# Sums of weights in the six-tile groups: four quarters of 192 columns on all four column tiles of TensorE instead of three of 256

**Profiler page.** The page is one execution under the profiler, slowest core; times in us unless marked ns, Lnnn a source line. Parts: engine busy times, 40 slices in busy tenths (PEclk is TensorE's granted clock), DMA queues, the critical chain, the costliest instruction groups (busy, mean ns, idle before and its releaser), DMA issues.

```text
span 302.2 us, 8288 instructions
## 1 busy us (share of the span) xinstructions
PE 266.6 (88%) x3510; PEld 138.2 (46%) x3510; DVE 251.8 (83%) x384; ACT 234.2 (78%) x349; POOL 45.1 (15%) x55
## 2 busy tenths in 40 slices
PE   2737999899899999989999999899999789998950
PEld 1224667566555545544444444344443335433520
DVE  2791699977978979787899998889999998999824
ACT  1433598897888797987998969989978798967950
POOL 8322222121121111211111110000003000001201
PEclk9965999999999999999999999999999999999995
DMA  6999999999999999999999900000000000000010
GB/s 171 184 103 103 104 105 105 105 105 105 106 105 105 105 105 106 103 117 106 105 103 105 98 7 26 2 2 4 0 2 2 0 37 2 0 3 2 0 37 26
DMA packets 35636, 20.48 MB, mean 68 GB/s; under 512 B 1872, under 2 KB 34960, under 8 KB 35472
## 3 DMA queue, kind: packets, MB, share of 16 engines
q0 software_dynamic: 33936, 16.78, 67.1%
q1 hardware_dynamic: 1664, 3.18, 3.2%
HBM read 69.24 MB, written 1.05 MB: 233 GB/s over the span
## 4 chain that ended last, share of the span: by engine, by line
PE 53%; issue 19%; DVE 10%; ACT 8%; DMA 6%; POOL 2%; POOLq 1%; DVEq 0%; ACTq 0%
PE acc L899 24%; PE acc L902 11%; PE pairs L848 8%; DMA raw<-adj_dram 6%; PE hist L864 4%; DVE xm L657 4%; ACT wts L407 4%; DVE wts L664 3%; ACT mask L394 1%; DVE ent_part L751 1%; POOL raw L335 1%; PE acc L827 1%; PE misc L876 1%; PE acc L914 1%; POOL rstd L344 1%
## 5 line engine op out<-in xcount | busy, mean ns | idle before, releaser
L664 DVE SCALAR_TENSOR_TENSOR wts<-pb,q_bend,xm 128x768 f32<-128x768 f32 (+2 forms) x160 | 167.3, 1068 | 19.8 <-PE acc L902 18.9
L407 ACT ACTIVATE wts<-wts,q_bias,unit 128x768 f32<-128x768 f32 (+2 forms) x160 | 165.6, 1071 | 21.5 <-DVE wts L664 20.6
L899 PE MATMUL acc<-wts,ent_sb 128*32 128x384 f32 (+2 forms) x1280 | 156.7, 512 | 7.5 <-ACT wsum_sb L459 4.2
L902 PE MATMUL acc<-wts,onesf 128*32 128x256 f32 (+1 forms) x1152 | 98.9, 355 | 0.0
L902 PEld LDWEIGHTS acc<-wts,onesf 128*32 128x32 f32 x1152 | 44.4, 110 | 67.4 <-issue 61.1
L899 PEld LDWEIGHTS acc<-wts,ent_sb 128*32 128x32 f32 x1280 | 42.8, 109 | 31.9 <-ACT wts L407 12.3
L394 ACT COPY mask<-pairs 128x384 int32<-128x384 int32 (+2 forms) x80 | 36.5, 501 | 23.8 <-PE pairs L848 23.6
L335 POOL DMA_DIRECT2D raw<-adj_dram x40 | 33.3, 835 | 129.0 <-PE pairs L848 128.2
L657 DVE TENSOR_TENSOR xm<-mask,drow 128x768 uint16<-128x768 uint16 (+2 forms) x80 | 46.3, 578 | 1.4 <-ACT drow L449 1.3
L848 PE MATMUL pairs<-ident,raw 128*128 128x128 bf16 x512 | 37.9, 227 | 8.1 <-DMA raw<-adj_dram 8.1
L848 PEld LDWEIGHTS pairs<-ident,raw 128*128 128x128 bf16 x512 | 30.3, 101 | 21.9 <-issue 12.3
(11 more groups left out here) (129 smaller groups left out, 127.2 us busy)
## 6 DMA issues: line engine op xcount, KB each, us to landing
raw<-adj_dram POOLq DMA_DIRECT2D x16, 512.0 KB, 35.3
raw<-adj_dram POOLq DMA_DIRECT2D x16, 384.0 KB, 24.2
raw<-adj_dram POOLq DMA_DIRECT2D x7, 256.0 KB, 15.5
ent_nat<-ent_blocks_dram SPq DMA_DIRECT2D x1, 1024.0 KB, 5.1
x_sb<-x_dram SPq DMA_DIRECT2D x2, 256.0 KB, 9.0
out_dram<-y SPq DMA_DIRECT2D x2, 256.0 KB, 2.0
x_sb<-x_dram SPq DMA_DIRECT2D x2, 192.0 KB, 9.0
out_dram<-y SPq DMA_DIRECT2D x2, 192.0 KB, 1.9
```

Source lines behind the costliest of these rows:

```text
L407: act.activation(part, part, ACT.Exp, bias=q_bias[:, b:b + 1], scale=unit[:, :]).then_inc(w_done, 1)
L664: dve.scalar_tensor_tensor(wts[:, i % SLOTS, 0:n], pb[:, P * TILE0[g]:P * TILE0[g] + n], q_bend[:, b:b + 1], half_of(xm[:, i // 2 % (XS // ...
L899: pe.matmul(acc[0][to:to + Q, 0:n], ent_sb[:, b, Q * f:Q * f + Q], part[:, n * k:n * k + n], start=(b == 0), stop=(b == NB - 1))
L902: ins = pe.matmul(acc[1][Q * k:Q * k + Q, 0:P * m], onesf[:, 0:Q], part[:, P * t:P * t + P * m], start=(b == 0), stop=(b == NB - 1))
```

**Starting point.**

| | before |
|---|---|
| median of three runs | 306.16 us |
| the profiled execution | 304.23 us |
| its span in the trace | 302.2 us |
| TensorE busy | 266.6 us, 88% |
| VectorE busy | 251.8 us, 83% |
| ScalarE busy | 234.2 us, 78% |
| GpSimd busy | 45.1 us, 15% |

**Reference program.**

```python
Wh = item_embs @ W                      # item_embs is x
We = entity_embs @ W
scores = (Wh @ a1)[:, None] + (We @ a2)[None, :]
e = jnp.where(scores > 0, scores, ALPHA * scores)      # ALPHA = 0.2
e = jnp.where(adj > 0, e, NEG_BIG)
attention = jax.nn.softmax(e, axis=1)
h_prime = attention @ entity_embs + item_embs
out = _layernorm(x + jax.nn.elu(h_prime), axis=-1)
```

**Modification.** Where a group has six tiles, its 768 columns of weights are summed in four quarters of 192 columns, one on each column tile, in place of three of 256. A quarter is then one and a half tiles. The rows of the other groups are as they were. What goes with it: the copies of the sums (ScalarE's for group 1, VectorE's for group 4) take 128 partitions of 192 columns in place of 96 of 256; `add_none` has two matmuls of 192 columns for each half in place of one of 256 and one of 128; and `turn_sums` has four matmuls in place of two, two of them with 64 of the 128 columns as weights, and the reciprocal reads them in another order.

```diff
--- before.py
+++ after.py
@@ -270,6 +270,15 @@
 
             return [(k, t, min(fourth(g), SIZES[g] - t)) for k, t in enumerate(range(0, SIZES[g], fourth(g)))]
 
+        def sum_cols(g):
+
+            return P * SIZES[g] // QUADS if SIZES[g] % QUADS == 2 and SIZES[g] > 2 else P * fourth(g)
+
+        def sum_parts(g):
+
+            w = sum_cols(g)
+            return [(k, at, min(w, P * SIZES[g] - at)) for k, at in enumerate(range(0, P * SIZES[g], w))]
+
         def features_at(g, t):
             at = P * (t % half(g)) + F * (t // half(g))
             return slice(at, at + F)
@@ -300,6 +309,10 @@
 
             return plan[s] if s >= 0 else GROUP_PAIRS
 
+        def split(g):
+
+            return sum_cols(g) % P > 0
+
         def slot(j):
             return j % (RING // 2)
 
@@ -453,10 +466,10 @@
                 if g:
                     act.wait_ge(turn_back_mm, g)
                 act.wait_ge(spread_mm, min(g + 2, NG))
-                rows_of_sums = Q * len(fourths(g))
+                rows_of_sums = Q * len(sum_parts(g))
                 features_taken = act.activation(acc_sb[:, 0:P * half(g)], acc[0][:, 0:P * half(g)], ACT.Copy)
                 if g + 1 < NG:
-                    act.activation(wsum_sb[0:rows_of_sums, 0:P * fourth(g)], acc[1][0:rows_of_sums, 0:P * fourth(g)],
+                    act.activation(wsum_sb[0:rows_of_sums, 0:sum_cols(g)], acc[1][0:rows_of_sums, 0:sum_cols(g)],
                                    ACT.Copy).then_inc(acc_free, 1)
                 else:
                     features_taken.then_inc(acc_free, 1)
@@ -679,8 +692,12 @@
                 k, c, n = len(fourths(g)), fourth(g), SIZES[g]
                 order = lambda a: a.rearrange("p (k c) -> p k c", c=c)
                 dve.wait_ge(turn_sums_mm, g + 1)
-                dve.reciprocal(order(total[:, 0:n]), sums[:, 0:QUADS * c].rearrange("p (c k) -> p k c", k=QUADS)[:, 0:k, :]
-                               ).then_inc(sums_taken, 1)
+                if split(g):
+                    dve.reciprocal(total[:, 0:n].rearrange("p (h r) -> p h r", h=2),
+                                   sums[:, 0:n].rearrange("p (r h) -> p h r", h=2)).then_inc(sums_taken, 1)
+                else:
+                    dve.reciprocal(order(total[:, 0:n]), sums[:, 0:QUADS * c].rearrange("p (c k) -> p k c", k=QUADS)[:, 0:k, :]
+                                   ).then_inc(sums_taken, 1)
 
             def finish(g, part):
                 n = SIZES[g]
@@ -718,12 +735,12 @@
             def finish_last():
 
                 g = NG - 1
-                n, sums = SIZES[g], Q * len(fourths(g))
+                n, sums = SIZES[g], Q * len(sum_parts(g))
                 y_g, e_g, x_gr = y[:, 0:n, :], e[:, 0:n, :], x_sb[:, TILE0[g]:TILE0[g] + n, :]
                 pos = wts[:, 0, 0:n * F].rearrange("p (t f) -> p t f", f=F)
                 dve.wait_ge(w_used, STEPS)
                 dve.wait_ge(turn_sums_mm, g)
-                dve.tensor_copy(wsum_sb[0:sums, 0:P * fourth(g)], acc[1][0:sums, 0:P * fourth(g)]).then_inc(last_wsum, 1)
+                dve.tensor_copy(wsum_sb[0:sums, 0:sum_cols(g)], acc[1][0:sums, 0:sum_cols(g)]).then_inc(last_wsum, 1)
                 for part in (0, 1):
                     finish(g, part)
                 dve.wait_ge(att_done, NG)
@@ -898,8 +915,8 @@
                         to = F * k + Q * f
                         pe.matmul(acc[0][to:to + Q, 0:n], ent_sb[:, b, Q * f:Q * f + Q], part[:, n * k:n * k + n],
                                   start=(b == 0), stop=(b == NB - 1))
-                for k, t, m in fourths(g):
-                    ins = pe.matmul(acc[1][Q * k:Q * k + Q, 0:P * m], onesf[:, 0:Q], part[:, P * t:P * t + P * m],
+                for k, at, m in sum_parts(g):
+                    ins = pe.matmul(acc[1][Q * k:Q * k + Q, 0:m], onesf[:, 0:Q], part[:, at:at + m],
                                     start=(b == 0), stop=(b == NB - 1))
                 ins.then_inc(w_used, 1)
 
@@ -912,12 +929,10 @@
                 for f in range(2):
                     to = F * k + Q * f
                     pe.matmul(acc[0][to:to + Q, 0:n], ent_part[:, Q * f:Q * f + Q], none_half(g), start=False, stop=False)
-                for q, t, m in fourths(g):
-                    t0, t1 = max(t, half(g) * k), min(t + m, half(g) * (k + 1))
-                    if t0 < t1:
-                        at = P * (t0 - half(g) * k)
-                        ins = pe.matmul(acc[1][Q * q:Q * q + Q, P * (t0 - t):P * (t1 - t)], share[:, :],
-                                        none_half(g)[:, at:at + P * (t1 - t0)], start=False, stop=False)
+                for q, at, m in sum_parts(g):
+                    if at // n == k:
+                        ins = pe.matmul(acc[1][Q * q:Q * q + Q, 0:m], share[:, :], none_half(g)[:, at - n * k:at - n * k + m],
+                                        start=False, stop=False)
                 ins.then_inc(none_mm, 1)
 
             def turn_sums(g):
@@ -931,7 +946,13 @@
                     pe.wait_ge(last_wsum, 1)
                     pe.wait_ge(hist_copied, NG)
                     to = hist
-                for c in range(fourth(g)):
+                if split(g):
+                    even, odd = identf[:, 0:P:2 * Q], identf[:, Q:P:2 * Q]
+                    pe.matmul(to[:, 0:2], wsum_sb[:, 0:P], even, start=True, stop=True)
+                    pe.matmul(to[0:P // 2, 2:4], wsum_sb[:, P:3 * P // 2], even, start=True, stop=True)
+                    pe.matmul(to[P // 2:P, 2:4], wsum_sb[:, 0:P // 2], odd, start=True, stop=True)
+                    ins = pe.matmul(to[:, 4:6], wsum_sb[:, P // 2:3 * P // 2], odd, start=True, stop=True)
+                for c in range(0 if split(g) else fourth(g)):
                     ins = pe.matmul(to[:, QUADS * c:QUADS * c + k], wsum_sb[0:Q * k, P * c:P * c + P],
                                     identf[0:Q * k, 0:Q * k:Q], start=True, stop=True)
                 ins.then_inc(turn_sums_mm, 1)
```

**After the run.** New time over old: 0.9883, so faster.

The kernel with the change takes 301.44 us (median of four runs, 300.66 to 302.31) where the kernel before, beside it, takes 305.43 us (four runs, 304.44 to 306.54). The ratio is 0.9883, with a 95% interval of 0.9852 to 0.9914: 3.6 us faster, of 2.6 to 4.5. Predicted were 302.4 us, which is 3.8 us under a before of 306.16; from the 305.43 us measured beside the change the same 3.8 us lead to 301.6. The profiled executions are the finer scale here: spans of 302.2 and 298.5 us, 3.7 us apart.

The account below looks back on a forecast made before the run. TensorE was taken to bound group 1, VectorE most of group 4. Terms -3.41 + 0.2 - 0.1 - 0.05 - 0.05 + 0.5 - 0.7 - 0.2 = -3.8 us, from 306.16 to 302.4 us; range 300.5 to 305.4.

Parts of the forecast that it names:

- The price of a column: TensorE's column tiles: 0.833 ns per streamed column, the busiest tile setting a step; six-tile steps 1.067 us against 1.08 read.
- Steps of group 1: Six-tile steps of group 1: busiest tile 1280 to 1152 columns, 0.107 us less each, -3.41 us over 32 steps.
- none rows: None rows in group 1: busiest tile 192 columns instead of 256, only one half counted, -0.1 us (0 to -0.2).
- copy: Copies of the sums, ScalarE's at the turn to group 2 and VectorE's at the end: -0.05 us each.
- who takes over: Group 1, closest at its end where ScalarE rescales rows: +0.2 us allowed for other engines setting the pace (0 to 3.41).
- Turning: Turning the sums, in group 2 and at the end: two more 64-column matmuls, +0.25 us each, +0.5 (0 to +2.8).
- Group 4: Steps of group 4: VectorE gains 0.43 us, then loses its 0.28 wait, nothing afterwards; -0.7 us (0 to -1.4).
- The last steps: The last two steps, queued one behind the other: each 0.107 us shorter, together -0.2 us (-0.1 to -0.2).
- Shortage: Rival, chance 0.15: ScalarE or VectorE sets the pace in parts of group 1; half its gain lost, 304.1 us.
- turning in series: Rival, chance 0.11: mixed weight widths in `turn_sums` drain the array, +1.4 us at both places, 304.7 us.
- no gain: Rival, chance 0.07: head start of later work on free column tile 3 was worth what shorter sums bring, 306.2 us.
- the slower rival of the prediction: Rival, chance 0.05: more TensorE waiting in group 4 drops its clock to 1.2 GHz; ten such steps give 308.5 us.

Follow-up runs that it names:

- the filled tile: Kernel before, plus a fourth 256-column matmul in each six-tile step on the free column tile 3, its sums unread: 0.9992 of before.
- the full-width turning: Kernel with the change, but sums turned by four matmuls with 128 columns of weights, zeros either side of the copied sums: 301.62 us.
- the repeated run of the change: The unaltered kernel with the change, measured again beside the two kernels with none rows one step later: 300.67 us, 0.9869 of before.
- the change with the none rows moved: Kernel with the change, both halves of the none rows one step later (NONE_AT 28 and 30, not 27 and 29): 305.14 us, 1.0009 of before.

**Why the prediction was right, point by point.**

The 3.8 us of the sum came out as 3.7 in the trace, and the forecast was given the greatest chance. Several of its terms missed, and the misses cancelled in part; the size of the median's move, 4.0 us in that comparison, is the sum and a part of the scatter. By its own steps:

- *The price of a column* held: steps 1.08 to 0.97 us. The fourth tile's being free, read off two neighbouring groups, was shown by the filled tile.
- *Steps of group 1, none rows, copy, and who takes over*: -3.36 predicted, -3.59 measured. The term that missed is the allowance of +0.2 for shortage: nothing of that size was lost. Without it the three others give -3.56. Counting the none rows once was wrong too: the stretch with the first half went from 6.10 to 5.69 us (122.21 - 116.11 to 119.73 - 114.04), three steps and one half at 0.107 each; the one with the second from 7.36 to 6.83, four steps and one half, 0.53. So both halves gain. With 34 times 0.107, 3.63 us, nothing is left of the 0.05 that I gave the copy.
- *The busiest tile sets a step* was too narrow as a statement. It is the busiest sum between two full-array stretches. With even quarters and these positions both give the same number, and so the prediction could not tell.
- *Turning*: +0.25 a place predicted, +0.31 and +0.23 (with the copy's gain in it) measured. That the estimate came near is in part luck. It took the two 64-wide matmuls one after another at half of 0.23 us each; in the trace they run side by side, and the pair takes 0.22 us, the price of one full-width turning.
- *Group 4*: -0.7 predicted, -0.75 measured, for the reason given: 0.40 us by VectorE's third pair of exponents (0.43 in the sum), then the wait of 0.28 us, and nothing behind them.
- *The last steps*: -0.2, as predicted.
- *The start*: 0 predicted, +0.34 measured. The code up to there is the same in both kernels. In the traces of all runs group 1 starts at 78.9 to 80.0 us or at 81.0 to 81.2, the full-width turning's at 79.37, so that 0.34 us is scatter.
- *Shortage, turning in series, no gain*: none of them came. *The clock*: see below. TensorE's waits for ScalarE's weights in group 4 did grow, from 1.8 us in six waits to 3.5 us in eight, but none is over 0.8 us.

**What to carry to other kernels.**

Price a change on a column-tiled TensorE by columns on the busiest tile, summed between two full-array operations, and not by matmuls or by their mean duration: here a fourth tile cost nothing, and a lighter tile only pays if later work lands on it. Then ask, group by group, who is waiting for whom: the same 0.107 us a step was worth 3.3 us where VectorE waited for TensorE and 0.7 us where it didn't. Moving work by one step in a list of slots moves it past what else has that slot on the other engines: one step later cost 4.5 us here, with and without the change.

**What I had not expected of the hardware.**

The runs of each kernel fall into two clusters 1.7 us apart (before: about 304.4 and 306.1), and the traces point to TensorE's granted clock. In the start, where TensorE waits for loads (8.1 us between 12 and 32 us), the clock is at its lower level (0.50 of full, 1.2 GHz). In some executions it rises before the work of 30 to 35 us, in others after. Busy time and clock, the kernel before, and then the kernel with group 1 alone changed, which has the same code there:

```profile
25.00:30.00 5.00, 4.15 (x50) 2.24 (x50) 0.28 (x1) 1.12 (x3) 1.24 (x2) 0.50 1.35 103
30.00:35.00 5.00, 4.76 (x60) 3.41 (x59) 2.96 (x17) 2.19 (x5) 1.64 (x2) 0.95 1.25 103
```

```profile
25.00:30.00 5.00, 4.01 (x50) 2.24 (x50) 0.25 (x1) 1.12 (x3) 1.39 (x2) 0.50 1.34 103
30.00:35.00 5.00, 5.00 (x47) 2.81 (x46) 1.81 (x15) 1.50 (x4) 1.64 (x2) 0.50 1.25 102
```

The first reaches group 1 at 79.42 us, the second at 81.20. Of the fourteen traces, the five with a clock of 0.50 in 30 to 35 us reach it at 81.0 to 81.2, the nine others by 80.0; each of the five belongs to its kernel's upper cluster. A second such place is the end of group 3, where TensorE waits 2.2 us for VectorE's decoding. In the repeated run of the change the clock fell there, and groups 2 and 3 took 117.40 us in place of 115.76; after the fall TensorE did in 235 to 237.5 us, busy throughout, half as many matmuls as at full clock. The repeated run, then the first one:

```profile
235.00:237.50 2.50, 2.50 (x16) 0.77 (x12) 2.50 (x4) 2.50 (x3) 0.00 (x0) 0.50 0.00 0
```

```profile
235.00:237.50 2.50, 2.50 (x34) 1.00 (x29) 2.50 (x4) 2.50 (x3) 0.00 (x0) 1.00 0.00 0
```

So the slower rival of the prediction has its mechanism in this kernel, but it costs some 1.7 us, comes and goes between executions of one kernel, and sits at a wait that the change doesn't touch: it is 2.2 us in all fourteen traces. Two of them show the fall, the repeated run and the change with the none rows moved. Both have the new sums, and whether these make the fall likelier is not shown. In the stretch that I had named for it, 250 to 280 us, the clock stayed at 1.00 after the change.
